# Where the softmax division of two attentions is done: undivided values in one PSUM bank, divided in the layer norms

**Profile.** How to read it: one execution, slowest core, us unless ns; L and a number is a source line. 1 busy time by engine, 2 the same in 40 slices (tenths; PEclk the granted TensorE clock), 3 DMA queues, 4 the chain that set the end, 5 groups by cost and what they waited for, 6 DMA issues and landing times. The chain is left out here.

```text
span 3223.7 us, 53348 instructions
## 1 busy us (share of the span) xinstructions
PE 2864.3 (89%) x20480; PEld 1991.7 (62%) x20480; DVE 2087.8 (65%) x3335; ACT 1267.4 (39%) x2369; POOL 1413.7 (44%) x1292
## 2 busy tenths in 40 slices
PE   7997999999993338997999999999998699799999
PEld 6886666666662227885555555555554577578777
DVE  5342788888874335443788788787885688534443
ACT  1221444554543321111555555555555234222222
POOL 0000577777772210000778787787787344200000
PEclk9999899999995559997999999999999799899999
DMA  6554344433338975653222222222221422222210
GB/s 250 184 210 150 102 111 112 110 109 107 107 85 175 170 171 200 224 206 116 66 77 71 67 79 69 70 77 68 76 71 34 146 96 89 92 98 92 92 40 33
DMA packets 248893, 362.71 MB, mean 113 GB/s; under 512 B 37792, under 2 KB 152608, under 8 KB 248640
## 3 DMA queue, kind: packets, MB, share of 16 engines
q1 hardware_dynamic: 248640, 359.29, 38.3%
HBM read 223.35 MB, written 134.76 MB: 111 GB/s over the span
## 5 line engine op out<-in xcount | busy, mean ns | idle before, releaser
L701 ACT ACTIVATE cross_weights<-cross_et 128x512 f32<-128x512 f32 x1024 | 556.6, 596 | 433.0 <-PE cross_et L587 393.4
L763 DVE TENSOR_REDUCE cross_shift<-cross_mx 128x1 f32<-128x1024 f32 x512 | 608.9, 1218 | 33.6 <-PE cross_mx L570 28.4
L732 POOL TENSOR_TENSOR cross_chain<-cross_chain,cross_weights 128x1024 f32<-128x1024 f32 x192 | 454.1, 2397 | 0.0
L701 ACT ACTIVATE self_weights<-self_et 128x512 f32<-128x512 f32 x576 | 316.4, 595 | 344.7 <-PE self_et L587 338.0
L587 PE MATMUL cross_et<-cross_q_stack,cross_k_stack 99*128 99x512 f32 x1024 | 434.1, 450 | 5.8 <-ACT cross_weights L701 2.9
L732 POOL TENSOR_TENSOR cross_chain<-cross_weights 128x1024 f32<-128x1024 f32 x128 | 311.8, 2436 | 219.1 <-ACT cross_weights L701 219.1
L759 DVE CUSTOM_DVE_ANT_0 self_mx<-self_mx,self_tri 128x128 f32<-128x128 f32 (+7 forms) x512 | 374.3, 776 | 23.5 <-PE self_mx L570 17.6
L570 PE MATMUL cross_mx<-cross_k_stack,cross_q_stack 97*128 97x512 f32 x1024 | 342.4, 417 | 19.1 <-DMA cross_k_stack<-len_mask 17.6
L587 PEld LDWEIGHTS cross_et<-cross_q_stack,cross_k_stack 99*128 99x128 f32 x1024 | 191.7, 187 | 231.8 <-ACT cross_weights L701 219.7
L722 POOL TENSOR_TENSOR self_pair<-self_weights 128x896 f32<-128x896 f32 (+3 forms) x256 | 328.3, 1304 | 0.0
L570 PE MATMUL self_mx<-self_k_stack,self_q_stack 97*128 97x512 f32 (+3 forms) x768 | 230.9, 383 | 37.3 <-DVE self_shift L759 19.7
(11 more groups left out here) (182 smaller groups left out, 4946.1 us busy)
## 6 DMA issues: line engine op xcount, KB each, us to landing
self_k_stack<-k_split SPq DMA_DIRECT2D x192, 128.0 KB
self_q_stack<-q_split SPq DMA_DIRECT2D x192, 128.0 KB
cross_k_stack<-k_split SPq DMA_DIRECT2D x192, 128.0 KB
cross_q_stack<-q_split SPq DMA_DIRECT2D x192, 128.0 KB
proj_raw<-in_xt SPq DMA_DIRECT2D x16, 1024.0 KB, 8.5
v_heads<-proj_v_batch SPq DMA_DIRECT2D x8, 2048.0 KB, 8.3
q_split<-proj_stage0hi SPq DMA_DIRECT2D x16, 512.0 KB, 3.9
q_split<-proj_stage0lo SPq DMA_DIRECT2D x16, 512.0 KB, 4.8
```

The source lines that it names most:

```text
L701: act.activation(pt[n % 2][buffer][:, at:at + width], et[m % E_BANKS][:, 0:width], ACT.Exp, scale=SCALE)\
L732: pool.tensor_tensor(chain[n % 2][c][:, :], so_far[:, :], pt[n % 2][i][:, :], ALU.add).then_inc(sum_done, 1)
L763: dve.tensor_reduce(out, scores(n, j, 0, S), AX.X, ALU.max, negate=True).then_inc(mx_read, 1)
```

**Timings so far.**

- median of 3 runs: 3218.58 us (3214.4 to 3224.22)
- the profiled execution: 3225.54 us, its span 3223.7 us
- mean granted TensorE clock: 0.939
- self, from its first to its last instruction, about: 330 to 975 us
- norm1: from 975 us
- cross: 1525 to 2495 us
- mlp: 2495 to 2780 us
- busy over the span: PE 89%, PEld 62%, DVE 65%, ACT 39%, POOL 44%

**Reference program.**

```
z  = mha(x, x, Wq1, Wk1, Wv1, causal=True);         x1 = layernorm(x + z)
z  = mha(x1, context, Wq2, Wk2, Wv2, causal=False); x2 = layernorm(x1 + z)
z  = relu(x2 @ fc1.T + b1) @ fc2.T + b2;            x3 = layernorm(x2 + z)
out = x3 + softmax(x3 @ context.T) @ context

mha: softmax((Q @ K.T) / sqrt(32)) @ V, for each of 4 x 16 heads, heads side by side in the features
```

**Modification.** In `attend` the division goes. One bank `acc` in place of two; the freed one becomes a third `et` bank. ACT copies the whole bank (undivided values and sums, 128x512) to SBUF once a head, `copy_acc(n - 1)` ahead of its exponential 7 of head n in self and 10 in cross; `values(n, 0)` waits for that copy. SP stores the values with four DMAs, in whole runs of 256 columns (so the tiles lie in DRAM in another order, `row_block`), and the sums, one partition of each quarter, with a fifth into `den` (64 heads x 1024). norm1 and mlp load `den` first, PE turns it (8 transposes), DVE takes one reciprocal of 128x512; and for each row tile a new multiply of 128x512 takes z from PSUM times the reciprocals of the 16 heads into `zn`, from which the old step reads. PE's next `turn_z` waits for that multiply.

```diff
-    E_BANKS = 2
+    E_BANKS = 3
-        rden = s.sb("rden", [P, 2 * P])
-        zt = [s.sb(f"zt{i}", [P, 2, P]) for i in range(2)]
+        acc_sb = [s.sb(f"acc_sb{i}", [P, HALF]) for i in range(2)]
-        acc = [s.bank(f"acc{i}") for i in range(2)]
+        acc = s.bank("acc")
...
             def store(n):
-                sp.wait_ge(z_done, n + 1)
+                sp.wait_ge(acc_copied, n + 1)
                 for r in range(HPG):
-                    first, second = query_blocks(r)
-                    sp.dma_start(rows[:, first:second + 1:second - first, :], zt[n % 2][r * DK:(r + 1) * DK, :, :])\
-                      .then_inc(z_out[n % 2], 16)
+                    sp.dma_start(rows[r, :, :], acc_sb[n % 2][r * DK:(r + 1) * DK, 0:2 * P]).then_inc(z_out[n % 2], 16)
+                sp.dma_start(den[n, :].rearrange("(r x) -> r x", r=HPG), acc_sb[n % 2][0:P:DK, 2 * P:]).then_inc(z_out[n % 2], 16)
...
             def values(n, h):
                 if h == 0:
                     pe.wait_ge(v_in[n % RING], 16 * (n // RING + 1))
-                    wait(pe, z_done, n - 1)
+                    wait(pe, acc_copied, n)
...
+            def copy_acc(n):
+                act.wait_ge(av_done, HALVES * (n + 1))
+                wait(act, z_out[n % 2], 16 * (HPG + 1) * (n // 2))
+                act.activation(acc_sb[n % 2][:, :], acc[:, :], ACT.Copy).then_inc(acc_copied, 1)
+
             for n in range(HEADS):
                 for k in range(NE):
+                    if k == half_end[0] + 2 and n:
+                        copy_acc(n - 1)
                     exps(n, k)
+            copy_acc(HEADS - 1)
...
-            def outputs(n):
-                dve.wait_ge(av_done, HALVES * (n + 1))
-                wait(dve, z_done, n)
-                dve.reciprocal(rden[:, :], acc[n % 2][:, 2 * P:]).then_inc(rden_done, 1)
-                dve.wait_ge(rden_done, n + 1)
-                wait(dve, z_out[n % 2], 16 * HPG * (n // 2))
-                dve.tensor_tensor(zt[n % 2][:, :, :].rearrange("p a s -> p (a s)"), acc[n % 2][:, 0:2 * P], rden[:, :], ALU.mult)\
-                   .then_inc(z_done, 1)
...
             for n in range(HEADS):
...
-                if n:
-                    outputs(n - 1)
-            outputs(HEADS - 1)
...
+            def reciprocals():
+                dve.wait_ge(den_turned, 1)
+                dve.reciprocal(rden[:, :, :], den_rows[:, :].rearrange("p (c h) -> p c h", c=NC)).then_inc(rden_done, 1)
             def residual(b, c):
-                dve.scalar_tensor_tensor(y[i][:, :], z_rows[i][:, :], keep0[:, n, :],
+                dve.tensor_tensor(zn[i][:, :].rearrange("p (h k) -> p h k", h=H), z_rows[i][:, :].rearrange("p (h k) -> p h k", h=H),
+                                  rden[:, c, b * H:(b + 1) * H].unsqueeze(2).broadcast_to([P, H, DK]), ALU.mult).then_inc(zn_done, 1)
+                dve.wait_ge(zn_done, n + 1)
+                dve.scalar_tensor_tensor(y[i][:, :], zn[i][:, :], keep0[:, n, :],
                                          x[c][:, :], ALU.mult, ALU.add).then_inc(y_done, 1)
```

More of the change, by code:

```diff
@@ L379, in _, with attend @@
                 batch(b, b == B - 1)
-def attend(nc, stage, causal, ident, tri, scr, z_t):
+def attend(nc, stage, causal, ident, tri, scr, z_t, den):
     q_split, k_split, v_heads, len_mask = scr
@@ L590, in exp_block, with quarters @@
                 last.then_inc(et_done, 1)
[L592 removed]
+            def quarters(at, lhs, rhs, present, start):
                 last = None
@@ L632, in values @@
                 elif h == 0:
-                    last = sums(n, lambda a, z: weights(n, 0, a, z), from_tile(0))
+                    last = sums(lambda a, z: weights(n, 0, a, z), from_tile(0))
                 else:
@@ L636, in values @@
                     for c in range(2):
-                        last = sums(n, lambda a, z: chain[n % 2][c][:, a:z], from_tile(0))
+                        last = sums(lambda a, z: chain[n % 2][c][:, a:z], from_tile(0))
                 last.then_inc(av_done, 1)
@@ L826, in tile_after, with norm1 @@
     return None if isinstance(b, int) and b == B - 1 else (b + 1, c + ahead - NC)
-def norm1(nc, stage, ident, x_rows, z_t, g_row, b_row, keep0, keep1, x1_rows, x1t, key_mask):
+def norm1(nc, stage, ident, x_rows, z_t, den, g_row, b_row, keep0, keep1, x1_rows, x1t, key_mask):
     with ExitStack() as ctx:
@@ L850, in norm1 @@
         z_rows = [s.bank(f"z_rows{i}") for i in range(R)]
+        den_sb = s.sb("den", [B * H, S])
+        den_rows = s.bank("den_rows")
+        rden = s.sb("rden", [P, NC, B * H])
+        zn = [s.sb(f"zn{i}", [P, D]) for i in range(R)]
         consts_in, ready = s.sem("consts_in"), s.sem("ready")
@@ L1043, in _, with turn_den @@
         def _(pe):
+            def turn_den():
+                pe.wait_ge(den_in, 16)
+                for c in range(NC):
+                    last = pe.transpose(den_rows[:, c * B * H:(c + 1) * B * H], den_sb[:, row_block(c, True)],
+                                        ident[0:B * H, 0:B * H])
+                last.then_inc(den_turned, 1)
             def turn_z(b, c):
@@ L1046, in turn_z @@
                 pe.wait_ge(xz_in[c], 32 * (b + 1))
-                wait(pe, y_done, n - R + 1)
+                wait(pe, zn_done, n - R + 1)
                 for d in range(ND):
@@ L1066, in _, with mlp @@
             batches(pe, batch)
-def mlp(nc, stage, ident, x1_rows, z_t, keep0, keep1, gains, w1, b1, w2, b2, x3_rows):
+def mlp(nc, stage, ident, x1_rows, z_t, den, keep0, keep1, gains, w1, b1, w2, b2, x3_rows):
     with ExitStack() as ctx:
@@ L1099, in mlp @@
         z_rows = [s.bank(f"z_rows{i}") for i in range(2)]
+        den_sb = s.sb("den", [B * H, S])
+        rden = s.sb("rden", [P, NC, B * H])
+        zn = [s.sb(f"zn{i}", [P, D]) for i in range(2)]
         consts_in, w_in, w_split_hi, w_split = (s.sem(n) for n in ("consts_in", "w_in", "w_split_hi", "w_split"))
@@ L1183, in _, with reciprocals @@
         def _(dve):
+            def reciprocals():
+                dve.wait_ge(den_turned, 1)
+                dve.reciprocal(rden[:, :, :], up[0][:, :].rearrange("p (c h) -> p c h", c=NC)).then_inc(rden_done, 1)
             def sum2(b, h, t):
@@ L1380, in _, with turn_den @@
         def _(pe):
+            def turn_den():
+                pe.wait_ge(den_in, 16)
+                for c in range(NC):
+                    last = pe.transpose(up[0][:, c * B * H:(c + 1) * B * H], den_sb[:, row_block(c, False)],
+                                        ident[0:B * H, 0:B * H])
+                last.then_inc(den_turned, 1)
             def turn_z(b, h, t):
@@ L1383, in turn_z @@
                 pe.wait_ge(xz_in[t], 32 * (2 * b + h + 1))
-                wait(pe, y_done[0], n - 1)
+                wait(pe, zn_done, n - 1)
                 for d in range(ND):
@@ L1737, in build @@
         project(nc, "proj1", xt, xt, None, wq1, wk1, wv1, sel, iota, scr)
-        attend(nc, "self", True, ident_sb, tri, scr, z_t)
-        norm1(nc, "norm1", ident_sb, x, z_t, g1, s1, keep0, keep1, x1_rows, x1t, key_mask)
+        attend(nc, "self", True, ident_sb, tri, scr, z_t, den)
+        norm1(nc, "norm1", ident_sb, x, z_t, den, g1, s1, keep0, keep1, x1_rows, x1t, key_mask)
         project(nc, "proj2", x1t, ctxt, key_mask, wq2, wk2, wv2, sel, iota, scr)
-        attend(nc, "cross", False, ident_sb, tri, scr, z_t)
-        mlp(nc, "mlp", ident_sb, x1_rows, z_t, keep0, keep1, (g2, s2, g3, s3), w1, b1, w2, b2, x3_rows)
+        attend(nc, "cross", False, ident_sb, tri, scr, z_t, den)
+        mlp(nc, "mlp", ident_sb, x1_rows, z_t, den, keep0, keep1, (g2, s2, g3, s3), w1, b1, w2, b2, x3_rows)
         attend_context(nc, "last", ident_sb, x3_rows, ctx_rows, ctxt, out)
```

46 lines of the change are left out of this document (31 added, 15 removed).

**After the run.** The edit saved 3.4% of the run time.

The change takes 3108.43 us (median of 4 runs, 3103.45 to 3113.65), the kernel before on the same chip 3218.4: a ratio of 0.9657 (95% interval 0.9635 to 0.968). It is 110 us faster where 132 were forecast, and lies in the range, 21 us above the predicted 3087. The profiled execution has a span of 3111.9 us, 111.8 less than before. In the table each stage runs from the first start of one group of instructions to its last (self and cross: the matmuls into `et`; mlp: from cross's last to the first of `last`), so that the rows add up.

A forecast was written before the change was run, and what follows sets the result against it. In the attentions PE's weight loads were taken to wait for ACT's exponentials and DVE's reductions. Terms -83 - 67 + 4 + 16 - 2 = -132 us took the profiled 3225.5 to 3093.5, by the median 3087; range 3045 to 3150.

The forecast's parts named there:

- Self, -83: Self attention: earlier tile 6 reduction and earlier values save 1.3 us a head, 83 us over 64 heads.
- 0.99 us because tile 6 is reduced earlier: Self, first part: with the division off DVE, tile 4's load and the maxima's transpose come 0.99 us earlier a head.
- Cross, -67: Cross attention: exponent loads come 0.62 us earlier in one half, 0.42 in the other; 1.04 us a head, 67 us.
- DVE's saved 2.1 us give nothing here: Cross: the 2.1 us a head saved on DVE bring nothing, as its reductions began when their scores were there.
- The single bank, 0 to 0.1 us: Attentions: giving up one of two accumulation banks costs nothing but 0.1 us left in self.
- the rival of the late copy: Attentions: ACT's copy comes late, PE waits with the values; 0.5 to 1 us a head, 3119 to 3151; chance 0.1.
- Norm1, +4 (0 to 8): Norm1: multiplies hidden behind DMA; the load of den, part of the reciprocal and one last multiply cost 4 us.
- Mlp, +16 (0 to 30): Mlp: added multiplies delay hidden_lo and the next unit's statistics, 13 us, plus about 3 at the start for the reciprocal.
- The term of 1.8 us a unit: Mlp: of four 0.69 us multiplies one is swallowed, one costs 0.42, the others 0.69 each; 7 units, 13 us.
- Small parts, -2: End of each attention: a 0.6 us copy replaces 2.1 us of DVE work, less a fifth DMA; -2 us for both.
- The rival that PE is full: PE's matmuls already follow one another as fast as they can, so only added norm work remains: 3237 us; chance 0.06.
- the next wait takes half: Attentions: reductions, POOL sums or maxima rows set the pace; self gains 0.6, cross 0.5 a head: 3167 us; chance 0.17.

The follow-up runs named there:

- banks2: The change with two score banks in place of three, the third left unused: 3264.21 us, 1.0096 of the kernel before.
- recip_added: The change with an unused VectorE reciprocal of the copied sums added in self, ahead of tile 6's reduction: 3143.28 us, 0.9754 of the kernel before.
- div_pool: The change with the old mlp; cross divides out of the copy, VectorE taking the reciprocal, GpSimd multiplying: 3104.71 us, 0.9578 of the kernel before.
- copy_late: The change with ScalarE's copy one exponential later (ahead of 9 in self, 12 in cross): 3166.87 us, 0.9778 of the kernel before.
- div_kept: The change's banks and copy, but VectorE divides out of the copy in both attentions; old norm1 and mlp: 3715.9 us, 1.1493 of the kernel before.
- zn_psum: The change with divided rows of both layer norm stages written back into PSUM, where the sum reads them: 3105.75 us, 0.9611 of the kernel before.

**Why the prediction was right in direction and too large in size.**

- **Self, -83; measured -78.5.** 1.23 us a head in place of 1.3, and by the expected steps: the maxima's transpose comes 4.39 us after the head's start (640.66 to 645.05) where it came after 5.36, 0.97 earlier for 0.99, and the part behind it takes 4.24 us for 4.50, 0.26 less for 0.3. The load of tile 4 is no longer behind DVE, and the values come right behind the copy or rather behind PE's own order: 0.21 us after the copy's end, not under 0.1. The step "0.99 us because tile 6 is reduced earlier" needs the third bank: without it both parts give 22 us, with it 78.5 (banks2); and with it a reciprocal alone at the old place takes 30 back (recip_added).
- **Cross, -67; measured -69.9.** 13.8 us a head. The half without the copy gained 0.68 us for the 0.62 worked out. That DVE's saved 2.1 us give nothing here held for the reciprocal, 1.73 of them: with it back on VectorE cross is 882.1 (div_pool).
- **The single bank, 0 to 0.1 us.** So it is in self, by a hair: one exponential later costs 30 us, the price that the rival of the late copy gave for 0.5 us a head (32). The Trainium skill's advice to double-buffer ("Trainium Kernel Development and Optimization", Best Practices) speaks of overlapping DMA with compute; the prediction carried it over to a bank between PE and ACT. No run shows that loss in the change, where the values stand idle 0.37 us as before; copy_late, with 0.87, does. In cross the copy's place in ACT's row, which the sum took as it stood, cost 12 to 15 us.
- **Norm1, +4 (0 to 8); measured +7.9 up to cross's start, and more in other runs.** From self's last matmul into `et` to norm1's last transpose the two kernels with the old norm1 take 199.4 us (before) and 197.5 (div_kept), the eleven with the added multiply 205.2 to 224.3, in the middle 210.9. The change's own profile has the least of these, so the term was too small, and that 7.9 lies in its bounds is luck.
- **Mlp, +16 (0 to 30); measured +26.9: the step that failed.** From the first `hidden_lo` to the last it took 20.3 us more for 13, ahead of the first 6.1 for 3. The term of 1.8 us a unit came out in size and not in kind. In the unit shown the last `hidden_lo` reaches PE 17.43 us after the unit's first up matmul (2500.91 to 2518.34), in that of the earlier trace rows after 15.65 (2628.42 to 2644.07): 1.78 later. But in zn_psum, which has the multiplies without the slow sums, it is 16.58, in its second unit. So the multiplies cost 0.93, half of what the term took for them, and the sums the other 0.85. The term left these at their old 0.75 us, though the change moves their first operand from PSUM to SBUF, and with two operands there a sum beside GpSimd's x2 lost 1.0 us. That the two errors cancel is luck.

  What made mlp longer than forecast is mostly a term put at nothing, PE's clock. Behind the wait for x2 PE waits for nobody, and up to the next unit's first up matmul it takes 13.23 us in the unit shown (2521.74 to 2534.97) and 11.53 in that of the earlier trace rows, with the lower clock in the first and not in the second. The seven units that another follows are 20.0 us longer together: up to the end of the wait for x2 11.4, behind it 8.6. The two units of zn_psum show the price with the waits the same. Why the clock falls in one of them and not in the other is not shown.
- **Small parts, -2; nothing of it is seen,** and 1.8 us came up elsewhere.

The difference to the sum, 20 us, is 12 in mlp, 5 in self, 5 on the way to cross and 2 in the rest, less 3 in cross (by the table). That the time is within the range rests on cross and self; of the terms for the norm stages one was too small and the other made up of the wrong parts. The rival that PE is full fell with the first row of the groups, and "the next wait takes half" with the heads of 13.8 us.
